# A new order of TensorE's turn in the second layer of a two-layer graph network, with part of the first turn ahead of the source rows

## The diff under test

Both halves of the selections now come together, then four of the five source transposes, the W2 products, and last the fifth source transpose, which waits for the SELT copy. ScalarE copies SELT before M2 and SRCT after it. A message sum takes the edge attributes first, the selection second, the source rows last. Before the source rows of turn 0 are waited for, TensorE does turn 0's whole selection, two of its three main message products and its H1T products.

```diff
@@ fast_scalar
                     if t < NB:
-                        act.wait_ge(src_made, t + 1)
-                        nc.scalar.copy(SRCT[:, :], pw[:, bank6 - 128:bank6 + 512]).then_inc(src_kept, 1)
+                        act.wait_ge(sel_made, t + 1)
+                        nc.scalar.copy(SELT[:, :], pw[:, bank4:bank4 + 640]).then_inc(sel_kept, 1)
...
                     if t < NB:
-                        act.wait_ge(sel_made, t + 1)
-                        nc.scalar.copy(SELT[:, :], pw[:, bank4:bank4 + 640]).then_inc(sel_kept, 1)
+                        act.wait_ge(src_made, t + 1)
+                        nc.scalar.copy(SRCT[:, :], pw[:, bank6 - 128:bank6 + 512]).then_inc(src_kept, 1)
@@ fast_tensor
+                def from_h1(t):
+                    pe.wait_ge(h1t_made, t + 1)
+                    if t >= 1:
+                        pe.wait_ge(z2_kept, t)
+                    for half in range(2):
+                        at = slice(half * 512, half * 512 + 512)
+                        last = nc.tensor.matmul(z[:, at], w2[0], H1T[:, t % 2, at], start=True, stop=False,
+                                                skip_group_check=True)
+                    last.then_inc(w2a_made, 1)
+
+                def message(k, to, w, v):
+                    return nc.tensor.matmul(to, w, v, start=(k == 0), stop=(k == 2), skip_group_check=True)
+
...
                         if t >= 1:
+                            from_h1(t)
                         pe.wait_ge(m2_kept, t + 1)
...
                         pe.wait_ge(src_kept, t + 1)
-                        pe.wait_ge(sel_kept, t + 1)
...
+                        message(0, srcs[:, 0:P], w1[2], ea[:, :, MAIN:])
+                        message(1, srcs[:, 0:P], w1[0], SELT[:, 512:640])
+                        message(2, srcs[:, 0:P], w1[1], SRCT[:, 0:P]).then_inc(rest_made, 1)
+                        if t >= 1:
+                            message(0, msg, w1[2], ea[:, :, 0:MAIN])
+                            message(1, msg, w1[0], SELT[:, 0:512])
+                        message(2, msg, w1[1], SRCT[:, P:]).then_inc(msg_made, 1)
...
-                        for j in range(4):
+                        for j in range(CHUNKS):
                             last = select(t, j)
+                        last.then_inc(sel_made, 1)
+                        if t == 0:
+                            pe.wait_ge(ea_in[0], 32)
+                            message(0, msg, w1[2], EA[:, 0, :, 0:MAIN])
+                            pe.wait_ge(sel_kept, 1)
+                            message(1, msg, w1[0], SELT[:, 0:512])
+                            from_h1(0)
                         pe.wait_ge(yg_in[t % E_SLOTS], 16 * TILES * (t // E_SLOTS + 1))
                         if t >= 1:
                             pe.wait_ge(rest_kept, t)
-                        for c in range(TILES):
...
+                        for c in range(4):
+                            nc.tensor.matmul(srcs[:, c * P:(c + 1) * P], YG[:, t % E_SLOTS, c, :], ident,
+                                             is_transpose=True, start=True, stop=True, skip_group_check=True)
...
                     if t < NB:
-                        pe.wait_ge(src_kept, t + 1)
-                        for j in range(4, CHUNKS):
-                            last = select(t, j)
-                        last.then_inc(sel_made, 1)
+                        pe.wait_ge(sel_kept, t + 1)
+                        nc.tensor.matmul(tail[:, 384:512], YG[:, t % E_SLOTS, 4, :], ident, is_transpose=True, start=True,
+                                         stop=True, skip_group_check=True).then_inc(src_made, 1)
```

More of the change, by code:

```diff
@@ L765, in fast_tensor @@
                     if t >= 0:
-                        pe.wait_ge(h1t_made, t + 1)
                         if t >= 1:
[L768 to L773, removed]
+                            from_h1(t)
                         pe.wait_ge(m2_kept, t + 1)
```

## The program it belongs to

```python
h = relu(layernorm(x))
x = x + ((1 + eps) * h + segment_sum(h[src], dst)) @ W + b
h = relu(layernorm(x))
msg = relu(concat([h[dst], h[src], edge_attr, u[0]]) @ W1.T + b1)
agg = segment_sum(msg, dst)
x = x + relu(concat([h, agg, u[0]]) @ W2.T + b2)
```

## The kernel as it stood

| | |
|---|---|
| time, median of 3 runs (lowest to highest) | 966.42 us (965.85 to 966.82) |
| the profiled execution's own time; its span | 967.47 us; 965.7 us |
| layer 2 in 440 to 920 us: busy PE, DVE, POOL, ACT | 472.7, 456.1, 364.8, 186.3 of 480 us |
| main message passes (L799) of consecutive turns start | 639.17, 649.55, 659.93 us |
| ScalarE's SELT copy, mean | 0.71 us |
| ScalarE's two M2 copies, mean | 0.59 and 0.27 us |
| granted TensorE clock, 420 to 440 us and 440 to 920 us | 0.65, 0.99 |

### Its profile

How to read it: one execution, slowest core, us unless ns; L and a number is a source line. 1 busy time by engine, 2 the same in 40 slices (tenths; PEclk the granted TensorE clock), 3 DMA queues, 4 the chain that set the end, 5 groups by cost and what they waited for, 6 DMA issues and landing times.

```text
span 965.7 us, 16852 instructions
## 1 busy us (share of the span) xinstructions
PE 881.1 (91%) x4469; PEld 608.9 (63%) x4469; DVE 879.3 (91%) x2437; ACT 586.7 (61%) x1328; POOL 690.6 (72%) x743
## 2 busy tenths in 40 slices
PE   0499999999999999954999999999999999999997
PEld 0366666666666666643666666667666666666664
DVE  3699999999999999937899999999999999999994
ACT  0389999999999999971344334334334334334332
POOL 1777777777777777777777777777777777777710
PEclk9999999999999999986999999999999999999999
DMA  3569999999998999776688888888888888888854
GB/s 98 121 195 245 248 248 250 251 258 246 289 263 259 257 253 254 235 217 176 174 242 246 233 240 248 234 254 239 234 241 242 233 247 252 226 247 243 232 175 144
DMA packets 259744, 221.81 MB, mean 230 GB/s; under 512 B 66220, under 2 KB 229488, under 8 KB 259648
## 3 DMA queue, kind: packets, MB, share of 16 engines
q1 hardware_dynamic: 236464, 175.10, 61.6%
q0 software_dynamic: 22144, 45.40, 18.7%
q10 hardware_dynamic: 1040, 0.22, 0.1%
HBM read 143.56 MB, written 77.07 MB: 228 GB/s over the span
## 4 chain that ended last, share of the span: by engine, by line
PE 53%; DVE 29%; POOL 8%; issue 5%; DMA 1%; ACT 0%; POOLq 0%
DVE ST L496 14%; PE pw L799 13%; PE ps L777 12%; PE ps L771 9%; DVE OH L545 7%; PE pw L821 5%; DVE HE L535 4%; POOL XG L462 4%; PE pw L795 4%; POOL YS L445 3%; PE pw L814 3%; DVE RT L570 2%; PE pw L754 2%; PE ps L782 2%; PE pw L758 2%
## 5 line engine op out<-in xcount | busy, mean ns | idle before, releaser
L604 DVE STREAM_TRANSPOSE H1T<-YD 32x256 f32<-32x256 f32 x784 | 341.5, 436 | 10.1
L462 POOL DMA_INDIRECT XG<-in_x_dram,pair_windows x245 | 237.9, 971 | 90.2 <-issue 83.0
L452 POOL DMA_INDIRECT YG<-h_scratch,pair_windows x245 | 242.6, 990 | 76.8 <-issue 72.6
L445 POOL DMA_INDIRECT YS<-h_scratch,pair_windows x196 | 192.8, 984 | 55.0 <-issue 54.3
L630 ACT ACTIVATE H<-XD,NMR,RX 128x128 f32<-128x128 f32 x392 | 163.6, 516 | 3.0 <-DVE NMR L525 3.0
L679 ACT ACTIVATE H<-ps,c_cols 128x1024 f32<-128x1024 f32 x49 | 54.6, 1115 | 177.0 <-PE ps L782 177.0
L642 ACT ACTIVATE H<-pw,NMR,RX 128x128 f32<-128x128 f32 x392 | 142.4, 469 | 2.6 <-DVE NMR L525 1.4
L725 PE MATMUL ps<-OH,HE 128*128 128x368 f32 (+1 forms) x392 | 125.2, 462 | 0.0
L777 PE MATMUL ps<-OH,HE 128*128 128x368 f32 (+1 forms) x392 | 124.0, 459 | 0.0
L738 PE MATMUL ps<-RT,w0s 128*128 128x512 f32 x196 | 97.6, 619 | 21.0 <-ACT RT L652 20.4
L777 PEld LDWEIGHTS ps<-OH,HE 128*128 128x128 f32 x392 | 74.5, 190 | 55.9 <-issue 23.4
(11 more groups left out here) (91 smaller groups left out, 1440.9 us busy)
## 6 DMA issues: line engine op xcount, KB each, us to landing
XD<-in_x_dram SPq DMA_DIRECT2D x49, 512.0 KB, 5.8
x1t_scratch<-X1T SPq DMA_DIRECT2D x49, 512.0 KB
h_scratch<-H SPq DMA_DIRECT2D x49, 512.0 KB, 4.3
YD<-h_scratch SPq DMA_DIRECT2D x49, 512.0 KB, 5.5
XR<-x1t_scratch SPq DMA_DIRECT2D x49, 512.0 KB
out_dram<-XR SPq DMA_DIRECT2D x49, 512.0 KB, 2.8
EA<-in_eaT_dram SPq DMA_DIRECT2D x98, 160.0 KB, 3.8
XG<-in_x_dram,pair_windows POOLq DMA_INDIRECT x245
```

The source lines that it names most:

```text
L445: nc.gpsimd.indirect_dma_start(out=YS[:, t % D_SLOTS, c, :], out_offset=None, in_=h1_dram[0:min(t + 2, NB) * SUPER, :], in_offset=bass.Ind ...
L452: nc.gpsimd.indirect_dma_start(out=YG[:, t % E_SLOTS, c, :], out_offset=None, in_=h1_dram, in_offset=bass.IndirectOffsetOnAxis(ap=PW[:, t, ...
L462: nc.gpsimd.indirect_dma_start(out=XG[:, t % G_SLOTS, c, :], out_offset=None, in_=x, in_offset=bass.IndirectOffsetOnAxis(ap=PW[:, t, c, 0: ...
L604: last = nc.vector.transpose(h1t[f:f + BLOCK, :, n:n + BLOCK], h1[n:n + BLOCK, :, f:f + BLOCK])
```

## Expected

Layer 2 was taken as bound by TensorE, with VectorE close behind. A steady gain of 5.7 us and a one-time net gain of about 3.4 us make 9.1 us off: 957.3 us, range 953.5 to 962.0 us.

## Measured

Run time went down by 1.2%.

The changed kernel takes 954.93 us (954.68 to 955.24, four runs) against 966.28 us for four runs of the kernel before; the ratio is 0.9882, with a 95% interval of 0.9865 to 0.99. That is 11.4 us off where 9.1 us was forecast. The profiled execution took 954.71 us, with a span of 952.9 us.

A forecast was written before the change was run, and what follows sets the result against it.

The forecast's parts named there:

- Steady term: Each layer 2 turn: W2 products' first weight load no longer waits for the message copy; 48 x 0.12 us = 5.7 us off.
- Start term: Turn 0, once: four main passes and the H1T products leave the path after the source-row wait; net about 3.4 us off.
- the overrun of the H1T products: Turn 0: H1T is ready only at 444.57 us, so its products run a little past 445.68 us.
- The feared side: Fifth transpose or aggregation waits for ScalarE's later copies; turns grow 0.15 us, time about 970 us; chance of slower 0.05.

## Looking back

### Why the prediction was right, and which sizes were off

- **Main cause.** Layer 2 is paced by TensorE, which waits for no other engine in a steady turn, and the new order made each of its turns 0.153 us shorter, 10.380 to 10.227 us: 7.04 us over 46 turns, of 11.4 us in all (966.28 to 954.93 us). With the order alone, and no work of turn 0 ahead of the source rows, the kernel took 958.27 us (the kernel before, timed beside it and beside the runs named next, took 966.89 us). The larger part of the turn's gain is one stall. The products of the messages with W2 read ScalarE's copy of the messages, so their first weight load could not start before that copy ended, and by then TensorE had run out of other passes. Eight passes took 1.00 us before and 0.89 us after. With only two transposes moved ahead of these products in the old kernel, they took 0.90 us, the turn 10.28 us and the kernel 961.13 us. With the products put first in the new kernel, the stall came back and grew: turn 10.48 us, kernel 968.01 us. The prediction named this stall and sized it at 0.12 us; it measures 0.10 to 0.11.
- **What hid it.** The Trainium skill ("TensorE: Matmul & The Clock Gate", section "Architectural detail: the array is 16× 32×32, not 1× 128×128") says that TensorE can pull a weight load ahead of matmuls in flight. The trace agrees: without the wait the load starts 0.11 us before its pass; behind the wait both show the same start. By the same page of the Trainium skill, section "LDWEIGHTS (loading the stationary operand)", a load of 128 columns takes 128 / 1.2 = 107 ns as an estimate; the 0.11 us lost in each turn agrees with it, though the record of one load is 0.19 us long.
- **Steady term, sized too small.** The prediction counted 48 turns of 0.12 us, 5.7 us; 7.04 us was measured over 46. What it left out is a second loss of 0.05 us: a 64-column product stood right ahead of the H1T products, whose first load ran 0.06 us ahead of them instead of 0.11, and whose four passes took 1.77 us instead of 1.72. With just that product moved ahead of its two transposes in the old kernel they took 1.72 us, the turn 10.33 us and the kernel 964.66 us. The two losses, 0.11 and 0.05 us, add up to the 0.153 us within the reading of 0.01 us.
- **Start term, also too small, and built from the wrong parts.** For the work done ahead of the first source rows 3.4 us was forecast; up to the aggregation of turn 1 the kernel gained 4.46 us. The sum counted four main message passes (2.6 us; they took 2.79 us with the order alone) and the H1T products (1.77 us), less 1.0 us for the M2 copies that then lie open. It missed that the second half of the selections and the SELT copy also leave the path behind the source rows: with the order alone, nothing else ahead, 2.54 us of the 4.46 came, 1.83 of them from this. It also called the overrun of the H1T products a little and put it at nothing; they held the source transposes back to 17.73 us after the first selection, against 14.86 us in the kernel without them, 2.87 us. Net, the work done ahead is worth only 1.92 us there. That the term came out near is luck, as an overlooked gain and an overlooked loss partly cancel. Nor is 4.46 us exact: in four kernels whose source transposes wait only for these rows, they started 14.4 to 15.2 us after the first selection, latest in the kernel before, and why is open.
- **The clock in that place.** From 446 to 449 us the granted clock is 0.95 with the work done ahead, almost all of it at the 2.4 GHz level, after H1T products at 0.50, the 1.2 GHz level. Without that work it is 0.50 there. The messages of turn 0 run the faster for it (their first four 128-column passes took 0.54 us against 1.01 us), but the slow passes were moved ahead rather than saved: the four H1T passes took 446.30 - 442.74 = 3.56 us there against 1.72 us in a steady turn.
- **The end, not foreseen.** 0.58 us is given back: the last add on VectorE waits for the load of its operand XR, not for the last result of TensorE. VectorE no longer runs as far ahead, as the turn shrank to 10.227 us and its own work takes 10.21 us: the add of turn 46 starts 3.01 us after the aggregation of turn 47 begins (936.56 and 933.55 us), where it was 1.82 us before (948.75 and 946.93 us). This is read from the two traces; no run tests it.
- **The feared side did not come.** The fear was that the fifth transpose or the aggregation would wait for ScalarE's copies, which now end later, and lengthen each turn by 0.15 us. The SELT copy ends 0.67 us before the fifth transpose starts, and in steady turns TensorE waits for no copy. The forecast of 957.3 us was 2.4 us too high: the steady term was 1.3 and the start term 1.1 us too small, less the 0.6 us of the end. The other 0.6 us is not traced to a cause; layer 1 alone, with the same code, differed by up to 1.9 us between profiles.

### What to carry to other kernels

On an engine that looks busy throughout, compare the start-to-start time of a group of equal passes with its best pace elsewhere: 1.00 against 0.89 us for eight passes is a stall that no list of waits shows. Put independent work between a result and the products that read its copy, with enough margin for the first weight load, and keep narrow products from standing ahead of a weight load that has to hide. When work is moved ahead of a long wait, count what it delays and what it used to hide, not only what leaves the path. Before shortening TensorE's turn further, look at the next engine: VectorE's 10.21 us leaves 0.02 us of this one.

### What the runs showed of the hardware

- A wait that held back only the first weight load of a group cost 0.10 to 0.11 us in each turn here (eight passes 1.00 us against 0.89) and showed as no idle time of TensorE.
- The order of a 64-column product and two transposes, the same instructions, changed the turn by 0.05 us (10.38 to 10.33 us).
- The timeline puts a group's passes and its first weight load at the same start when the load was held (650.47 and 650.47 us), and the load 0.11 us ahead when it was not (654.37 and 654.48 us). A look at these two starts is a quick sign of this stall.
